# Attention on one core: PV products in two halves of tokens, product banks chosen by forecast durations, output evictions halved

### What does this kernel compute?

```python
# layer 0
scores = jnp.einsum('bhqd,bhkd->bhqk', Q, K) / scale
scores = jnp.where(causal, scores, jnp.float32(-jnp.inf))
attn = jax.nn.softmax(scores, axis=-1)
out = jnp.einsum('bhqk,bhkd->bhqd', attn, V)
# layer 1
attn = jnp.einsum('bqhd,bkhd->bhqk', q, k) ** 2
attn = jnp.where(mask, attn, 0.0)
o = jnp.einsum('bhqk,bkhd->bqhd', attn, v)
z = jnp.sum(attn, axis=-1)
o = o / (jnp.swapaxes(z, 1, 2)[..., None] + EPS)
```

### What was edited?

The PV products of a key tile become two steps, c = 0 for queries 0 to 511 and c = 1 for queries 512 to 1023; they stand at different places of the list (`PV_AT`: how many key tiles late, and after which j). For k >= 4 only c = 1 exists. ScalarE evicts each half by itself, after k = 3 and after k = 7, and the transposes of each half have their own places (`OTR_AT`). The "max" steps go through j within i. Banks are chosen when the program is built, by `Forecast`, which adds up durations of the engines and prefers a free narrow bank, else the one that is free first. Waits for a PR slot are for the second half.

```diff
@@ -414,10 +414,12 @@
 
 
 
-        COVER, PV_LAG = 13, (3, 3)
+        COVER = 13
+        PV_AT = (((1, 2), (2, 0)), ((1, 3), (2, 1)))
+        OTR_AT = (((6, 1), (4, 2)), ((7, 0), (3, 1)))
 
         def steps(L):
-            order = [(i, j) for j in range(4) for i in (1, 5, 0, 4, 3, 7, 2, 6)]
+            order = [(i, j) for i in (1, 5, 0, 4, 3, 7, 2, 6) for j in range(4)]
             todo = []
             for g in range(1, NQ) if L == 0 else ():
 
@@ -426,19 +428,23 @@
             todo += [("msc", NQ - 1), ("ms", NQ - 1)] if L == 0 else []
             lead = 2 + COVER if L == 0 else 0
             seq, todo = todo[:lead], todo[lead:]
-            for g in range(NQ):
+            for g in range(NQ + 1):
                 for n in range(TB * 4):
                     k, j = n // 4, n % 4
-                    seq.append(("st", g, k, j))
-                    if j == PV_LAG[L] and (g or k):
-                        seq.append(("pv", g, k - 1) if k else ("pv", g - 1, TB - 1))
+                    if g < NQ:
+                        seq.append(("st", g, k, j))
                     while todo:
                         seq.append(todo.pop(0))
                         if seq[-1][0] == "max":
                             break
-                    if g and k == 4 and j == 2:
-                        seq += [("otr", g - 1, 0), ("otr", g - 1, 1)]
-            return seq + [("pv", NQ - 1, TB - 1), ("otr", NQ - 1, 0), ("otr", NQ - 1, 1)]
+                    for c, (late, at) in enumerate(PV_AT[L]):
+                        of = g * TB + k - late
+                        if j == at and 0 <= of < NQ * TB and (c or of % TB < 4):
+                            seq.append(("pv", of // TB, of % TB, c))
+                    for half in range(2):
+                        if (k, j) == OTR_AT[L][half] and 0 <= g - half < NQ:
+                            seq.append(("otr", g - half, half))
+            return seq
 
         STEPS = {L: steps(L) for L in range(2)}
 
@@ -465,16 +471,49 @@
 
 
 
-        bank, bank_free, last_reader, last_taken = {}, {}, {}, {}
-
-        def oldest(choices):
-            return min(choices, key=lambda banks: max(last_taken.get(k, -1) for k in banks))
+        bank, bank_free, last_reader = {}, {}, {}
+
+        class Forecast:
+
+
+            HOP, FREE = 0.17, 0.06
+
+            def __init__(self):
+                self.pe = self.act = self.dve = self.pool = self.rows = 0.0
+                self.free, self.done = {}, {}
+
+            def until(self, banks):
+                return max(self.free.get(k, 0.0) for k in banks)
+
+            def choose(self, choices):
+                now = [banks for banks in choices if len(banks) == 1 and self.until(banks) <= self.pe]
+                if now:
+                    return max(now, key=lambda banks: (self.free.get(banks[0] ^ 1, 0.0), self.until(banks)))
+                return min(choices, key=self.until)
+
+            def products(self, banks, cost, since=0.0):
+                self.pe = max(self.pe, self.until(banks), since) + cost
+                return self.pe + self.HOP
+
+            def read_by_act(self, banks, since, cost):
+                self.act = max(self.act, since) + cost
+                for k in banks:
+                    self.free[k] = self.act + self.FREE
+                return self.act + self.FREE
+
+            def read_by_dve(self, banks, since, cost):
+                self.dve = max(self.dve, since) + cost
+                for k in banks:
+                    self.free[k] = self.dve + self.FREE
+                return self.dve + self.FREE
+
+        def moving(w):
+            return 0.03 + 0.00043 * max(w, 100)
 
         def take(key, banks, reader, label):
             bank[key] = banks[0]
             waits = []
             for k in banks:
-                last_taken[k] = len(bank)
                 if k in last_reader and last_reader[k] not in waits:
                     waits.append(last_reader[k])
                 last_reader[k] = (reader, label)
...
@@ -494,37 +532,62 @@
                             max_red.plan(key)
                             take(key, ((1, 5)[rows_out % 2],), max_red, key)
                             rows_out += 1
+            plan = Forecast()
             for st in STEPS[L]:
                 key = (L, b) + st
                 narrow = [(k,) for k in (6, 7, 0, 1, 2, 3)]
                 wide = ((0, 1), (2, 3), (6, 7))
                 if st[0] == "max":
-                    for c in range(len(max_chunks(st[2]))):
+                    for c, (c0, w) in enumerate(max_chunks(st[2])):
                         max_mm.plan(key + (c,))
                         max_red.plan(key + (c,))
-                        take(key + (c,), oldest(narrow), max_red, key + (c,))
+                        banks = plan.choose(narrow)
+                        take(key + (c,), banks, max_red, key + (c,))
+                        ready = plan.products(banks, moving(w) + (0.09 if c0 + w == (st[2] + 1) * P else 0.0))
+                        plan.rows = plan.read_by_dve(banks, ready, 0.14 + 0.00107 * w)
                 elif st[0] == "msc":
+                    plan.done[st] = plan.read_by_dve((), plan.rows, 0.9)
                     ms_ready.plan((L, b, "ms", st[1]))
                 elif st[0] == "ms":
                     for what in (ms_tr, mt_ready):
                         what.plan(key)
                     m_out.plan(key, 16)
                     m_rows.plan(key, 64)
-                    take(key, oldest(narrow), mt_ready, key)
+                    banks = plan.choose(narrow)
+                    take(key, banks, mt_ready, key)
+                    ready = plan.products(banks, 0.29, plan.done[("msc", st[1])])
+                    plan.done[st] = plan.read_by_dve(banks, ready, 0.2) + 4.5
                 elif st[0] == "st":
                     st_done.plan(key)
                     reader = p_dve if on_vector(L, st) else p_act
                     reader.plan(key)
                     p_mask.plan(key)
-                    take(key, oldest(wide if st[2] < 4 else narrow), reader, key)
+                    _, g, k, j = st
+                    banks = plan.choose(wide if k < 4 else narrow)
+                    take(key, banks, reader, key)
+                    w = S - k * P
+                    ready = plan.products(banks, moving(w) if k >= 4 else moving(512) + moving(w - 512),
+                                          plan.done.get(("ms", g), 0.0))
+                    ready = max(ready, plan.done.get(("pv", (g * TB + k - 2) // TB, (k - 2) % TB, 1), 0.0))
+                    read = (plan.read_by_dve(banks, ready, 0.34 + 0.0018 * w) if on_vector(L, st) else
+                            plan.read_by_act(banks, ready, 0.17 + 0.00083 * w))
+                    plan.pool = max(plan.pool, read) + 0.3
+                    plan.done[st] = plan.pool + plan.FREE
                 elif st[0] == "pv":
                     pv_done.plan(key)
-                    if st[2] == TB - 1:
+                    _, g, k, c = st
+                    since = max(plan.done[("st", g, k, 3)], plan.done.get(("evac", g - 1, c), 0.0) if k == 0 else 0.0)
+                    plan.done[st] = plan.products((4,), 0.05 + 0.00205 * (512 * (c + 1) - max(k * P, 512 * c)), since)
+                    if k == 4 * c + 3:
                         o_evac.plan(key)
+                        plan.done[("evac", g, c)] = plan.read_by_act((), plan.done[st], 0.6)
                 elif st[0] == "otr":
                     o_tr.plan(key)
                     on_ready.plan(key)
-                    take(key, (6 + st[2],), on_ready, key)
+                    banks = (6 + st[2],)
+                    take(key, banks, on_ready, key)
+                    ready = plan.products(banks, 0.6, plan.done[("evac",) + st[1:]])
+                    plan.read_by_dve(banks, ready, 0.65)
             for t in range(TB):
                 on_tr.plan((L, b, t))
                 ont_hi.plan((L, b, t))
...
@@ -975,22 +1038,22 @@
                         st_done.wait(act, key)
                         if g or k >= 2:
 
-                            pv_done.wait(act, (L, b, "pv") + ((g, k - 2) if k >= 2 else (g - 1, k + 6)))
+                            pv_done.wait(act, (L, b, "pv") + ((g, k - 2) if k >= 2 else (g - 1, k + 6)) + (1,))
                         else:
 
                             stk_kb.wait(act, (L, b, TB - 1, 1))
                         src = scores_of(key, k)
                         act.activation(PR[:, k % 2, j, k * P:S], src, ACT.Exp if L == 0 else ACT.Square,
                                        scale=1.0 if L else 0.25).then_inc(p_act.sem, 1)
-                    if st[0] == "pv" and st[2] == TB - 1:
+                    if st[0] == "pv" and st[2] == 4 * st[3] + 3:
+                        _, g, k, c = st
                         pv_done.wait(act, key)
-                        if st[1] > 0:
-
-                            o_tr.wait(act, (L, b, "otr", st[1] - 1, 1))
```

(34 more changed lines are left out.)

### What does the profiler show before the change?

The page is one execution under the profiler, slowest core; times in us unless marked ns, Lnnn a source line. Parts: engine busy times, 40 slices in busy tenths (PEclk is TensorE's granted clock), DMA queues, the critical chain, the costliest instruction groups (busy, mean ns, idle before and its releaser), DMA issues.

```text
span 2208.1 us, 31144 instructions
## 1 busy us (share of the span) xinstructions
PE 1869.2 (85%) x9994; PEld 1394.5 (63%) x9994; DVE 1322.2 (60%) x3190; ACT 670.7 (30%) x1215; POOL 606.1 (27%) x922
## 2 busy tenths in 40 slices
PE   4798877987379999961788788699999999999998
PEld 3544464444268889951544544478878877887886
DVE  7776257664723333346655646676676667667667
ACT  2435543554322222224664555310010011001000
POOL 5212351223636454025333433310101001010100
PEclk8889998998589999985899889799999999999999
DMA  9100000001323332121000000100000000000001
GB/s 360 45 3 2 2 1 2 2 3 65 110 89 100 109 97 67 32 80 45 1 1 1 1 1 14 40 29 19 29 10 29 19 20 24 24 19 20 29 9 38
DMA packets 57370, 87.94 MB, mean 40 GB/s; under 512 B 6548, under 2 KB 40854, under 8 KB 57240
## 3 DMA queue, kind: packets, MB, share of 16 engines
q1 hardware_dynamic: 51000, 61.35, 8.3%
q0 software_dynamic: 6240, 24.91, 3.5%
HBM read 56.74 MB, written 29.49 MB: 39 GB/s over the span
## 4 chain that ended last, share of the span: by engine, by line
PE 69%; DVE 15%; ACT 7%; issue 5%; POOL 3%; DMA 2%; SPq 0%; DVEq 0%; POOLq 0%; ACTq 0%
PE PS L1655 47%; PE PS L1772 6%; PE PS L1785 6%; ACT PR L983 3%; PE PS L1692 3%; DVE MP L1258 2%; PE PS L1743 2%; POOL slot_mem L824 1%; PE PS L1882 1%; DVE AC L1588 1%; PE PS L1666 1%; ACT KA L955 1%; DMA ON<-slot_mem,IX 1%; PE PS L1676 1%; DVE PR L1316 1%
## 5 line engine op out<-in xcount | busy, mean ns | idle before, releaser
L1588 DVE SCALAR_TENSOR_TENSOR AC<-PS,WP,AC 128x256 f32<-128x256 f32 x896 | 392.7, 479 | 205.1 <-PE PS L1655 199.9
L1655 PE MATMUL PS<-EH,XH 128*128 128x512 f32 x1024 | 410.2, 401 | 0.3
L1655 PE MATMUL PS<-EH,XL 128*128 128x512 f32 x1024 | 404.6, 395 | 0.0
L1655 PE MATMUL PS<-EL,XH 128*128 128x512 f32 x1024 | 404.4, 395 | 0.0
L983 ACT ACTIVATE PR<-PS 128x1024 f32<-128x1024 f32 (+4 forms) x448 | 268.6, 654 | 223.2 <-PE PS L1772 223.0
L871 POOL TENSOR_TENSOR EL<-ER,EH 128x1024 fp32r<-128x1024 f32 x32 | 77.4, 2417 | 639.2 <-ACT EH L1080 639.2
L788 POOL TENSOR_SCALAR_AFFINE_SELECT PR<-PR 128x128 f32<-128x128 f32 x512 | 147.2, 295 | 381.4 <-ACT PR L983 321.5
L1258 DVE TENSOR_REDUCE MP<-PS 128x1 f32<-128x512 f32 (+3 forms) x384 | 195.3, 551 | 89.9 <-PE PS L1696 68.2
L1655 PEld LDWEIGHTS PS<-EH,XL 128*128 128x128 f32 x1024 | 192.9, 188 | 45.7
L1655 PEld LDWEIGHTS PS<-EH,XH 128*128 128x128 f32 x1024 | 192.9, 188 | 45.6 <-DVE AC L1588 2.0
L1655 PEld LDWEIGHTS PS<-EL,XH 128*128 128x128 f32 x1024 | 193.1, 189 | 42.5
(11 more groups left out here) (289 smaller groups left out, 3014.2 us busy)
## 6 DMA issues: line engine op xcount, KB each, us to landing
slot_mem<-OT SPq DMA_DIRECT2D x68, 256.0 KB, 3.0
ER<-in_ew SPq DMA_DIRECT2D x64, 256.0 KB, 2.8
R<-in_w POOLq DMA_DIRECT2D x12, 896.0 KB, 5.1
RW<-in_w POOLq DMA_DIRECT2D x6, 896.0 KB, 5.7
XT<-slot_mem SPq DMA_DIRECT2D x39, 128.0 KB, 2.1
slot_mem<-YO SPq DMA_DIRECT2D x39, 128.0 KB, 1.7
R<-in_w SPq DMA_DIRECT2D x4, 896.0 KB, 6.2
X<-in_x SPq DMA_DIRECT2D x1, 2048.0 KB, 12.2
```

The lines of the kernel that those rows point to most:

```text
L1588: dve.scalar_tensor_tensor(out=acc, in0=PS[:, 2 + t % 4, e * D:(e + 1) * D], scalar=weights[:, t, e:e + 1], in1=acc, op0=ALU.mult, op1=ALU ...
L1655: ins = pe.matmul(out_, a, w, start=first and n == 0, stop=last and n == len(pairs) - 1, skip_group_check=True)
```

### How long did it take before?

| | |
|---|---|
| time, median of 3 runs | 2211.1 us (2208.28 to 2217.71) |
| the profiled execution's own time | 2209.75 us |
| its span | 2208.1 us |
| PE busy | 1869.2 us, 85% |
| DVE busy | 1322.2 us, 60% |
| ACT busy | 670.7 us, 30% |
| POOL busy | 606.1 us, 27% |
| PE's share of the chain that ended last | 69% |
| PV products (L1785) | 148.7 us on PE, x1536 |
| score products (L1772) | 125.1 us (KB) and 129.0 us (KA) on PE |
| exponentials and squares (L983) | 268.6 us on ACT, x448, mean 654 ns |
| output evictions (L992) | x16, median 1034 ns |

### Did it help?

Run time went up by 0.89%.

The kernel after takes 2229.8 us (median of 5 runs, 2227.0 to 2236.2), the kernel before 2212.5 us beside it: 0.9% slower, ratio 1.0089 with a 95% interval of 1.0073 to 1.0106.

A forecast was written before the change was run, and what follows sets the result against it. TensorE was taken as the limit in the four attention stretches, busy 374.7 of 423.0 us, so only 48.3 us of standstill could go; 9 + 8 + 2 = 19 us, less 4, leaves 15 us: 2196 us, range 2178 to 2213.

The forecast's parts named there:

- I take off 4 us because ScalarE starts later: Deduction of 4 us: ScalarE starts a key tile only after the second PV half two tiles back, behind one or two score products.
- counter-case: Layer 1, wide key tiles: late PR release starves ScalarE, every fourth score product waits 0.6 us, 32 times; 2230 us; slower: 0.10.
- Banks chosen by when they come free: Layer 0: with two shorter, spaced PV blocks, saves about half the score products' waits for banks ScalarE reads, 9 us of 18.6.
- The same columns, so the busy time stays: Four attention stretches: two blocks of four PV products keep the same columns, so TensorE's 374.7 us busy stay.
- 9 us of 18.6: Layer 0, both units: shorter spaced PV blocks and the bank choice save about half the score products' waits for banks.
- 2 us of tails: Layer 0: shorter tails of the two units, 1 us each, because only half is left to evict there.
- 4 us per unit: Layer 1, last narrow tiles: of 6.2 us waiting for mask, transposes' bank and eviction, 4 saved per unit, 8 for two.

### Why was the prediction wrong?

The prediction was 2196 us, with a gain of 15 us; the kernel took 2229.8 us and lost 17 us. The main cause of the loss is in layer 1: the second half of a key tile's PV products, whose end frees the slot of PR that ScalarE writes next, was placed behind two score products of a later key tile. With both halves put back together in layer 1, and the rules for banks, evictions and transposes kept, the kernel took 2188.1 us, 41.7 us less. Two things make up the loss. TensorE stands still: in the two units of layer 1 it is idle 46.5 us, against 24.5 us with the halves together. And it is busy longer, 194.7 against 177.4 us, about 10 us of it by the splitting itself and about 3 us by a lower clock; the rest stays open.

- **"I take off 4 us because ScalarE starts later": the step that failed, by its size.** Where it counted 4 us, TensorE stood still 22.0 us longer in layer 1. Score products waited 38.6 us for banks that ScalarE had not read (19.1 and 19.5 us a unit), against 2.9 us with the halves together. With the second half behind one score product instead of two, the layer-1 units took 103.6 and 105.4 us instead of 121.5 and 119.7 us (one run, 2194.1 us, 35.7 us less than the change), and TensorE's idle time in the second unit was 9.8 us instead of 23.6. The prediction's own counter-case named the wait (ScalarE starved for wide key tiles, every fourth score product waiting 0.6 us, 32 times, 2230 us). For the wide tiles its size is near: it makes 9.6 us a unit, measured were 9.2 us in the first. As much again, 9.9 us, were waits in narrow tiles, which it left out. That it landed on 2230 us is in part luck, since losses and gains that it left out cancel.
- **"Banks chosen by when they come free": counted for layer 0 alone, and likely part of the loss in layer 1.** In a wide tile three products hold the three pairs of banks until ScalarE starts, and the fourth must wait. A narrow tile's product has six banks to choose from, and yet one waited in each of the 16 narrow tiles of a unit: the forecast had given it a bank that an earlier product of the same tile had taken, although in one of them, worked out from the kernel's code, two banks lay unused. With the second half one score product earlier the plan no longer does this, so that comparison changes release and banks at once. No run kept the late halves and changed the choice of banks, so how much of the loss is the forecast's is not shown; the 9.9 us a unit are the waits that it could have avoided.
- **"The same columns, so the busy time stays": wrong.** The split of a PV block cost 0.31 us at a tile where nothing waited from the first product on, and there are 16 splits a unit. Over the second layer-1 unit the kernel with halves apart and an early release was busy 94.3 us against 89.6 us together; in layer 0 it is 127.0 against 123.4 us. The Trainium skill, "TensorEngine Tiling (Array Packing)", section "Key Properties", says that a change of tiling mode drains TensorE. The PV products (17 columns at four positions of the array) and the score products (128 by 128) alternate twice as often for a tile whose block is split. By that rule a split costs something each time, and the trace agrees with it; no run here held the spacing and took the change of mode away, so that the drain is the cause is not shown. Another part may be the loading of weights: in the tile measured, the fourth score product, which follows a PV block there, starts to load its weights only at its own start (both at 1309.05) and takes 0.68 us; with the halves together it follows a score product, its weights were being loaded 0.22 us ahead (1291.75 and 1291.97), and it takes 0.57 us. The PV products themselves take 2.10 us in two blocks and 1.91 in one.
- **Layer 0, "9 us of 18.6" and 2 us of tails: right in size, wrong in cause.** Its two units gained 10.0 us together. I had put that to the spacing and the banks alike. With the old rule for banks (and halves apart in layer 0) they took 145.1 and 146.5 us instead of 138.8: the bank choice is worth 14 us, of which 13.4 us are idle time of TensorE. With the halves together they took 135.9 and 136.0 us: the spacing cost 5.8 us. The remaining gain of about 2 us lies with the order of the maxima, the evictions and the transposes, which no run takes apart.
- **Layer 1, "4 us per unit" from mask and evictions: mostly not there.** The wait for the mask fell from 3.3 to 0.5 us, but it fell to 1.1 us without the extra lag too, and with the halves together the transposes still waited 3.5 us for a bank (1.7 before the change) and 0.8 us for an eviction (1.2 before). With the early evictions kept there, a unit took 100.0 and 101.8 us against 101.9 and 102.2 us before, a gain of 2.3 us for both where 8 were counted.

The sum by stages is 37.1 us lost in layer 1 and 10.0 us gained in layer 0, 27.1 us for the profiled pair (26.4 us apart). The medians are only 17.3 us apart. Two falls of the clock in the profiled run (below) are about 2.9 us of that; for the rest there is one profile of each kernel, and it stays open.

With both halves together in both layers, and so with only the banks, the order of the maxima, the evictions and the transposes changed, the kernel took 2185.7 us, 1.1% less than before.

### What carries over to other kernels?

When a block of products is moved later in an engine's order, ask first which buffer it frees and which engine waits for that buffer: count how many of the consumer's inputs can be held meanwhile (here three pairs of banks for wide tiles). One product ahead of the release added no idle time here; with the second, and the banks planned for it, a unit took 16 us more. Splitting a block of small-tile products between full-size ones has a price of its own, so it has to fill a wait that is really there. Choosing banks by forecast durations brought 14 us in layer 0, where maxima and score products share them, but a forecast that is wrong can pick a bank still to be read while others lie free: look for products that wait for a reader of their own tile.

### What was not expected of the hardware?

- A split PV block cost 0.31 us more than the whole one at the same tile (3.17 against 2.86 us), without a recorded wait in that time.
- The granted clock fell twice within the first layer-1 unit after the change. TensorE was busy 7.64 of 10 us at full granted clock, and in the next 10 us the mean granted clock was 0.83, so part of them at 1.2 GHz and the rest at 2.4 GHz; 30 us later it was busy 7.81 of 10 us and the same followed. The kernel after:

```profile
1110.00:1120.00 10.00, 7.64 (x54) 3.54 (x46) 3.37 (x10) 4.75 (x11) 4.04 (x14) 1.00 0.00 0
1120.00:1130.00 10.00, 8.04 (x41) 3.33 (x40) 4.63 (x4) 5.30 (x8) 2.31 (x8) 0.83 0.00 1
...
1150.00:1160.00 10.00, 8.08 (x40) 2.98 (x38) 4.63 (x4) 5.24 (x8) 2.06 (x7) 0.83 0.01 2
```

  The second key tile of the second and third group took 6.53 and 6.41 us there, against 5.02 and 5.04 us in the second unit, which is 2.9 us in all. Idle time alone does not explain the falls: in the kernel with only layer 0 put together, the same steps of the same unit (7.60 us busy in 10) were followed by none.
- The stretch between the two layers' attentions, which no edit touched, took from 573.8 to 580.4 us in the eight profiles, so a total of one run does not show an effect of a few microseconds; the length of the stage it acts in does.
